# Three pairs of batches instead of two, and the down products in another order

**Profile.** One profiled execution on the slowest core, in us unless ns is written; L12 is line 12 of the kernel. 1 busy time (PEld: TensorE's weight loads), 2 busy tenths in 40 slices (PEclk: granted clock), 3 DMA queues, 4 the chain that ended last, 5 costly groups with the idle time before them and its releaser, 6 DMA issues. The chain is left out here.

```text
span 297.9 us, 5623 instructions
## 1 busy us (share of the span) xinstructions
PE 291.9 (98%) x2024; PEld 272.4 (91%) x2024; DVE 224.1 (75%) x434; ACT 175.6 (59%) x292; POOL 22.0 (7%) x38
## 2 busy tenths in 40 slices
PE   8999999999999999999999999999999999999996
PEld 7999988999899988888899998988899998899995
DVE  2899687996868798897548978898625879788445
ACT  4788536883575655874247675686315578486431
POOL 0002401000200002100000100300000000300010
PEclk9999999999999999999999999999999999999999
DMA  5997669652642556464212614765020433210001
GB/s 161 311 359 196 153 193 265 204 208 82 152 170 50 200 142 188 167 208 109 74 35 72 202 48 149 200 212 183 0 73 0 155 130 106 73 35 2 0 3 35
DMA packets 49471, 39.49 MB, mean 133 GB/s; under 512 B 17700, under 2 KB 41124, under 8 KB 49444
## 3 DMA queue, kind: packets, MB, share of 16 engines
q1 hardware_dynamic: 48772, 38.29, 42.3%
q0 software_dynamic: 256, 0.52, 0.8%
q10 hardware_dynamic: 416, 0.33, 0.3%
HBM read 34.93 MB, written 3.93 MB: 130 GB/s over the span
## 5 line engine op out<-in xcount | busy, mean ns | idle before, releaser
L1084 PE MATMUL up_gate<-hT_split,wi_split 128*128 128x256 f32 x576 | 77.3, 284 | 0.7 <-DVE prod L793 0.5
L1084 PE MATMUL up_lin<-hT_split,wi_split 128*128 128x256 f32 x576 | 77.0, 283 | 0.0
L1084 PEld LDWEIGHTS up_gate<-hT_split,wi_split 128*128 128x128 f32 x576 | 72.5, 191 | 1.6 <-DVE prod L793 0.7
L1084 PEld LDWEIGHTS up_lin<-hT_split,wi_split 128*128 128x128 f32 x576 | 72.5, 191 | 0.0
L793 DVE TENSOR_TENSOR prod<-up_lin,prod 128x512 f32<-128x512 f32 x64 | 44.0, 688 | 36.0 <-PE up_lin L1084 23.9
L555 ACT ACTIVATE prod<-up_gate 128x512 f32<-128x512 f32 x64 | 38.3, 598 | 49.4 <-PE up_gate L1084 29.8
L1114 PE MATMUL down<-wo_split,prod_split 128*128 128x512 f32 x136 | 48.8, 399 | 0.6 <-DVE prod_split L798 0.6
L559 ACT CAST prod_split<-prod 128x512 fp32r<-128x512 f32 x64 | 39.2, 613 | 10.1 <-DVE prod L793 10.1
L798 DVE TENSOR_TENSOR prod_split<-prod,prod_split 128x512 fp32r<-128x512 f32 x64 | 43.7, 683 | 1.4 <-ACT prod_split L559 0.6
L1115 PE MATMUL down<-wo_split,prod_split 128*128 128x256 f32 x144 | 40.4, 281 | 0.0
L780 DVE TENSOR_TENSOR wi_split<-raw,wi_split 128x1024 fp32r<-128x1024 f32 x32 | 38.8, 1221 | 1.0 <-ACT wi_split L544 0.8
(11 more groups left out here) (92 smaller groups left out, 319.1 us busy)
## 6 DMA issues: line engine op xcount, KB each, us to landing
raw<-in_L_cond_Wi_dram SPq DMA_DIRECT2D x32, 512.0 KB, 4.8
raw<-in_L_cond_Wo_dram SPq DMA_DIRECT2D x16, 512.0 KB, 3.8
raw<-in_L_cond_sWi_dram SPq DMA_DIRECT2D x8, 256.0 KB, 5.8
out_dram<-out_sb SPq DMA_DIRECT2D x16, 128.0 KB, 1.8
x_sb<-in_x_dram SPq DMA_DIRECT2D x7, 256.0 KB, 2.8
h_spill<-h_blocks SPq DMA_DIRECT2D x28, 64.0 KB, 1.8
hT_blocks<-h_spill SPq DMA_DIRECT2D x7, 256.0 KB, 2.5
T_blocks<-in_L_cond_T_dram SPq DMA_DIRECT2D x48, 32.0 KB, 2.0
```

The source lines that it names most:

```text
L1084: last = nc.tensor.matmul(bank[:, j, :], wi_split[m][:, net, l, c, f * P:(f + 1) * P], hT_split[:, b % 2, r, c, :], start=i == 0, stop=i = ...
```

**Starting point.**

- time, median of 3 runs (lowest to highest): 299.52 us (299.49 to 300.3)
- the profiled execution's own time: 299.76 us
- its span in the trace: 297.9 us
- TensorE (PE) busy: 291.9 us, 98%
- weight loads (PEld) busy: 272.4 us, 91%
- VectorE (DVE) busy: 224.1 us, 75%
- ScalarE (ACT) busy: 175.6 us, 59%
- DMA, mean over the span: 133 GB/s
- granted TensorE clock: 9 in all 40 slices (90% of full speed or more)

**Computes.**

```python
Tb = T[fwd_steps - 1]                                   # T: (100, 256, 256)
h = x + einsum('bij,bjk->bik', Tb, x)                   # x: (8, 256, 256), float32
def _gated_ffn(x, wi0, wi1, wo):
    return gelu(x @ wi0) * (x @ wi1) @ wo               # 256 -> 1024 -> 256
share_out = _gated_ffn(h, sWi0, sWi1, sWo)              # the same weights for all batches
expert_out = _gated_ffn(h, Wi0[label], Wi1[label], Wo[label])
gate_in = concatenate([expert_out[:, 0], share_out[:, 0]], axis=-1)
weights = softmax(relu(gate_in @ g0) @ g1, axis=-1)
out = h + expert_out * w0 + share_out * w1
```

**Patch.** The pairs become (2, 3), (4, 5) and (6, 7); batches 0 and 1 are left single, and batch 1 (`HOST`) prepares h of both 2 and 3. The lists of SyncE, ScalarE and VectorE are rearranged for it, the last batch now closes a pair, and `down_chunk` runs the 512-column products of all its blocks first and the 256-column ones after. The diff is cut to its core.

```diff
-    TURN_T2, SPLIT_2 = 2, 4
-    PAIRS = ((3, 4), (5, 6))
+    PAIRS = ((2, 3), (4, 5), (6, 7))
+    HOST = PAIRS[0][0] - 1
...
-            if b == 1:
-                return {t: [(b + 1, k)] for t, k in ((1, 0), (2, 1), (3, 2), (4, 3), (5, 4), (6, 5))}
-            if b == 2:
-                return {t: [(b + 1, k)] for t, k in ((2, 2), (3, 3), (5, 4))}
+            if b == HOST:
+                return {t: [(b + 1, k)] for t, k in ((1, 0), (2, 1), (3, 2), (4, 3), (6, 4))}
             return {t: [(b + 1, k)] for t, k in ((1, 2), (2, 3), (3, 4), (4, 5))}
...
             load_expert(1, WI_HALF1 + WO)
             load_T(2)
             load_x(2)
+            load_expert(2, WI_HALF0)
             store(0)
-            load_expert(2, WI_HALF0 + WI_HALF1 + WO[:1])
+            load_T(3)
+            load_expert(2, WI_HALF1)
+            load_x(3)
             swap_h_blocks(2)
+            load_expert(2, WO[:1])
+            load_T(4)
             load_expert(2, WO[1:])
...
+            swap_h_blocks(3)
             load_x(4)
...
             def T_hi(b):
                 act.wait_ge(T_turned, b)
+                wait(act, h_ready, b - 1)
...
-                    if b in (0, 1) and t == H_TILE + 1:
+                    if b == 0 and t == H_TILE + 1:
                         h_add(b + 1)
                         turn_h(b + 1)
                     product(g0 + t)
...
-                    if b == 1 and t == TURN_T2:
+                    if b == HOST and t == 1:
                         turn_T(2)
-                    if b == 1 and t == SPLIT_2:
                         x_lo(2)
+                    if b == HOST and t == 2:
                         T_lo(2)
-                    if b == 2 and t == 1:
+                    if b == HOST and t == 4:
+                        h_add(2)
+                        turn_h(2)
+                    if b == HOST and t == 5:
                         turn_T(3)
+                        T_lo(3)
+                    if b == HOST and t == 6:
                         x_lo(3)
...
-                if b == 2:
-                    piece_lo(3, WO[1])
-                    h_add(4)
-                    turn_h(4)
-                    hT_lo(3)
+                if b == HOST:
+                    piece_lo(2, WO[1])
+                    h_add(3)
+                    turn_h(3)
+                    hT_lo(2)
...
             def down_chunk(b, net, c, of_f=range(FC)):
...
                 for f in of_f:
                     if b == 0 and c == 0 and f % FPH == 0:
                         pe.wait_ge(piece_split[WO[f // FPH]], 2 if net == EXPERT else 1)
...
-                        nc.tensor.matmul(bank[:, :, :], hi, wo_split[:, net, :, f, :], start=f == 0, stop=False)
-                    last = nc.tensor.matmul(bank[:, 0, :], lo, wo_split[:, net, HI, f, :], start=False,
+                        nc.tensor.matmul(bank[:, :, :], rows_of(HI, f), wo_split[:, net, :, f, :], start=f == 0, stop=False)
+                for f in of_f:
+                    last = nc.tensor.matmul(bank[:, 0, :], rows_of(LO, f), wo_split[:, net, HI, f, :], start=False,
                                             stop=f == FC - 1)
...
-                    if b in (0, 1) and t == H_TILE:
+                    if b == 0 and t == H_TILE:
                         h_product(b + 1)
-                    if b == 2 and t == 3:
+                    if b == HOST and t == 3:
+                        h_product(2)
+                    if b == HOST and t == TILES - 1:
                         h_product(3)
-                    if b == 2 and t == TILES - 1:
-                        h_product(4)
```

More of the change, by code:

```diff
@@ L442, in _ @@
             load_x(2)
+            load_expert(2, WI_HALF0)
             store(0)
-            load_expert(2, WI_HALF0 + WI_HALF1 + WO[:1])
+            load_T(3)
+            load_expert(2, WI_HALF1)
+            load_x(3)
             swap_h_blocks(2)
+            load_expert(2, WO[:1])
+            load_T(4)
             load_expert(2, WO[1:])
[L447 to L452, removed]
-            load_x(4)
[L454 to L459, removed]
+            swap_h_blocks(3)
+            load_x(4)
             for a, b in PAIRS:
@@ L466, in _ @@
                     load_x(b + 2)
-                swap_h_blocks(a + 2)
-                load_expert(b + 1, WI_HALF0 + WI_HALF1)
+                if a + 2 < B:
+                    swap_h_blocks(a + 2)
+                    load_expert(b + 1, WI_HALF0 + WI_HALF1)
                 store(a)
@@ L471, in _ @@
                     swap_h_blocks(b + 2)
-                load_expert(b + 1, WO)
+                    load_expert(b + 1, WO)
                 if b + 3 < B:
@@ L475, in _ @@
                     load_x(b + 3)
-            store(B - 2)
             store(B - 1)
@@ L594, in single @@
                         prod_hi(g0 + t - 1, product_of_net(*divmod(t - 1, TPN), HI))
-                    if t == 1 and b in (1, 2, B - 1):
+                    if t == 1 and b == HOST:
                         keep_h(b)
@@ L600, in single @@
                         T_hi(1)
-                    if b == 1 and t == SPLIT_2:
+                    if b == HOST and t == 1:
                         x_hi(2)
+                    if b == HOST and t == 2:
                         T_hi(2)
-                    if b == 2 and t == 1:
+                    if b == HOST and t == 5:
+                        keep_h(2)
+                        T_hi(3)
+                    if b == HOST and t == 6:
                         x_hi(3)
[L606 to L612, removed]
-                if b == 2:
-                    piece_hi(3, WO[1])
+                if b == HOST:
+                    piece_hi(2, WO[1])
                 prod_hi(g0 + TILES - 1, product_of_net(EXPERT, TPN - 1, HI))
@@ L617, in single @@
                     piece_hi(n, k)
-                if b == 2:
-                    hT_hi(3)
+                if b == HOST:
+                    hT_hi(2)
                 copy_small(b, SHARED, 0)
-                if b == 0:
-                    hT_hi(1)
-                if b in (1, 2):
+                if b == HOST:
                     piece_hi(b + 2, 0)
[L625 to L629, removed]
+                copy_small(b, EXPERT, 0)
+                if b == HOST:
                     piece_hi(b + 2, 1)
-                    hT_hi(2 * b)
+                hT_hi((1, 3)[b])
                 warm_exp(b)
@@ L648, in pair @@
                         keep_h(b)
-                    if f == 4:
+                    if f == 4 and a + 2 < B:
                         x_hi(a + 2)
-                    if f == 5:
+                    if f == 5 and a + 2 < B:
                         T_hi(a + 2)
@@ L677, in pair @@
                     if t == 0:
-                        hT_hi(a + 2)
+                        piece_hi(b + 1, WO[0])
                         warm_exp(a)
@@ L683, in pair @@
                         prod_hi(g0 + t - 1, product_of_net(slot, t - 1, HI))
-                    if t == 2:
+                    if t == 2 and a + 2 < B:
                         keep_h(a + 2)
-                        piece_hi(b + 1, WO[0])
+                        hT_hi(a + 2)
                 piece_hi(b + 1, WO[1])
@@ L689, in pair @@
                 copy_small(b, SHARED, 0)
-                piece_hi(b + 2, 0)
-                copy_small(b, EXPERT, 0)
-                piece_hi(b + 2, 1)
                 if b + 2 < B:
+                    piece_hi(b + 2, 0)
+                if one_part(b, EXPERT):
+                    copy_row(b)
+                else:
+                    copy_small(b, EXPERT, 0)
+                if b + 2 < B:
+                    piece_hi(b + 2, 1)
                     hT_hi(b + 2)
@@ L697, in pair @@
                 softmax_exp(b)
-                copy_small(b, EXPERT, 1)
+                if not one_part(b, EXPERT):
+                    copy_small(b, EXPERT, 1)
             act.dma_start(x_sb[:, :, :], x[0:1, :, :].rearrange("o (c p) d -> p (o c) d", p=P)).then_inc(x_landed, 16)
@@ L914, in single @@
                     dve.wait_ge(g1_landed, 16)
-                if b == 2:
-                    piece_lo(3, WO[1])
-                    h_add(4)
-                    turn_h(4)
-                    hT_lo(3)
+                if b == HOST:
+                    piece_lo(2, WO[1])
+                    h_add(3)
+                    turn_h(3)
+                    hT_lo(2)
                 sum_parts(b, SHARED, 0)
                 gate_terms(b, SHARED)
-                if b == 0:
-                    hT_lo(1)
-                if b in (1, 2):
+                if b == HOST:
                     piece_lo(b + 2, 0)
@@ L927, in single @@
                     sum_parts(b, EXPERT, 0)
-                if b in (1, 2):
+                if b == 0:
+                    hT_lo(1)
+                if b == HOST:
                     piece_lo(b + 2, 1)
@@ L931, in single @@
                 gate_logits(b)
-                if b in (1, 2):
-                    hT_lo(2 * b)
+                if b == HOST:
```

(51 more changed lines are left out.)

**After the run.** Slower: a run takes 0.54% more time than it did.

| | before | after |
|---|---|---|
| time, median of 16 runs each | 299.72 us | 301.31 us (300.29 to 304.07) |
| ratio, 95% interval | | 1.0054 (1.0039 to 1.0070) |
| profiled execution's own time | 299.76 us | 302.02 us |
| its span | 297.9 us | 300.1 us |
| TensorE busy | 291.9 us | 290.0 us |

The change made the kernel slower by 0.5%, 1.6 us, though TensorE is busy 1.9 us less. The first view tells where the time went: the list of TensorE's waits in the kernel after (who waited for whom, us in total, times, longest).

A forecast was written before the change was run, and what follows sets the result against it. TensorE was taken to bound the kernel nearly everywhere. The terms -1.1 (third pair), -1.5 (down order), -1.2 (old waits) and +1.6 (new wait) summed to -2.2 us, giving 297.3 us, range 295.4 to 299.2.

The forecast's parts named there:

- The third pair takes 1.1 us out of TensorE's stream: In 14 groups, six 512-column products (1.36 us) replace twelve 256-column ones (1.44 us), taking 1.1 us from TensorE's stream.
- The down order takes 1.5 us: In the down products, 512- and 256-column couples cost 0.347 us ungrouped from alternation, instead of 0.353: about 1.5 us over 240.
- VectorE is busy about 33 us in the new host batch: In batch 1, two more splits at 1.22 us raise VectorE's 30.41 us in the old host to about 33 of 38.
- From that, 1 to 2 us of waiting before the product of h, against 1.2 us of old waits that go: Mid batch 1, TensorE waits 1 to 2 us (1.6 summed); old waits of batches 1 and 2, 0.55 and 0.62, go.
- The cause of it, a queue of work on VectorE: Before batch 1's product of h, a transposition, two splits and two weight pieces queue behind batch 0's gate: 1 to 2 us.
- The later pairs and the tail stay: After the first pair, the later pairs and the kernel's tail should stay as they are; no time change counted.
- The way to the other side, 301 us by 5 us of waits at both products of h and the first opening: VectorE falls behind throughout batch 1; TensorE waits some 5 us at both products and first pair's opening: 301 us; slower 0.09.

**Why the prediction was wrong.**

The main cause: batch 1 now has to prepare h for two batches, and that preparation is one chain of loads and hand-overs between the engines' fixed lists that ends too late at each of its links. TensorE's waits rose from 2.0 to 5.2 us, 3.2 us more, and that is more than the third pair and the down order gave. With the same three pairs and down order, but T and x of batch 2 loaded earlier, x of batch 3 in a buffer of its own and split a tile earlier, the first product of h a tile later, and the trip of batch 3's h through HBM ahead of the next T, the kernel took 297.5 us against 299.9 (ratio 0.9927, 0.9909 to 0.9945).

- *The third pair takes 1.1 us out of TensorE's stream.* Its mechanism is there: in the kernel after, the 14 groups of 512-column products of the last pair run from 231.65 to 250.71 us, 1.36 us a group as forecast. The third pair was not timed by itself.
- *The down order takes 1.5 us.* Right in direction, too large. The order alone measured 0.7 us (0.4 to 1.0). A couple takes 0.349 us instead of 0.353, not 0.347: I had priced a 512-column product among its like by the pair's groups, 0.227 us, but eight of them in a down chunk take 1.84 us, 0.230 each.
- *VectorE is busy about 33 us in the new host batch.* It was 33.8.
- *From that, 1 to 2 us of waiting before the product of h, against 1.2 us of old waits that go.* This is the term that failed. At that product TensorE waited 2.24 us, and I had looked for no other place. The old waits of batches 1 and 2 were 1.5 us by starts (0.70 and 0.78), where I had read 1.2 off the busy times. And TensorE waited 1.15 us more at the second product of h, where 0.78 had stood in the old host, 1.07 at the opening of the first pair, 0.33 at that pair's third tile and 0.42 ahead of the last expert's down products: 5.2 us against 2.0.
- *The cause of it, a queue of work on VectorE.* In part. With T and x of batch 2 loaded earlier and nothing else changed, VectorE worked through its list without a break, and TensorE still waited 0.85 us at the first product of h: that much is the queue that I had forecast at 1 to 2 us. At the second product VectorE came to x 0.63 us after ScalarE had handed it over. But the amount of work was not what made TensorE wait, since in the kernel in which no product of h waits VectorE did the same work, 33.4 us in a batch of 38.2. What I left out were the loads: T and x of batch 2 landed at about 54.5 and 55.0 us, behind four weight pieces, with ScalarE idle 1.91 us for x; x of batch 3 had to wait until h of batch 2 freed the single x buffer (issued at 66.35 us, landed at 71.94, split ready at 73.89, product at 73.95); and the trip of batch 3's h stood behind eight transfers of T. Before the change batch 1 prepared a single h, whose product came at 66.26 us, so the same late landing cost nothing.
- *The later pairs and the tail stay.* They did, nearly. The 0.56 us that TensorE had waited for the split of the last tile at the close of the last pair are now 0.42 us, at the close of the last batch: there ScalarE copies a weight piece (285.94 to 286.99 us) before it splits the last tile.
- *The way to the other side, 301 us by 5 us of waits at both products of h and the first opening.* Time, size and places came about as this sentence said (301.3 us, 5.2 us); its reason, that VectorE falls behind through the whole of batch 1, did not hold, as VectorE stood idle for loads and hand-overs in it. I gave it far too small a chance.

The sum with measured terms: -1.1 for the pair (by the trace), -0.7 for the down order, +3.2 for the waits is +1.4 us; measured +1.6. That they agree so well is in part luck, since the waits are those of one execution, the slowest of those that kept the clock; its span is 2.2 us longer than that of the profiled execution before, 0.55 of it at the start-up. In the repaired kernel 1.5 us of waits are left, 0.6 less than before, and the same sum gives -2.4 us; measured -2.2 (by the ratio) to -2.4 (by the medians). In the twelve of 16 executions that kept the clock the median was 300.80 us, 1.1 us above before; the four with a mean clock of 0.994 took 302.50 to 304.07 us, which lifts the median of all to 301.31.

Moving only the first product of h one tile later shows how a repair can fail: its wait went, the wait at the second product grew to 2.6 us, and the kernel took 302.3 us (301.0 in the six of 12 executions that kept the clock). TensorE only came sooner to data that were still on their way. Loading T and x of batch 2 earlier alone brought the data forward: 1.4 us of the first wait went, the others stayed as they were, and the kernel took 300.4 us instead of 301.3 (instead of 300.8, where the clock was kept).

**What to carry to other kernels.**

When a stage gets a second preparation to do, do not add up engine time only: write down for each load and hand-over when it can start (which buffer must be free, what stands ahead of it in the issuing queue) and compare that with when TensorE comes to its result. A wait that is removed by letting TensorE come sooner to one link can return at the next, while data that come sooner were a gain here even at a single link, so judge a repair by the chain's end. Here a second buffer for one operand, an issue order by need and two steps moved by a tile brought the changed kernel from a ratio of 1.0054 to 0.9927, some 3.8 us, twice the 1.8 us of TensorE work that the change itself saves.

**What the runs showed of the hardware.**

A wait of TensorE can cost more than its length. When only the first product of h was moved one tile later, the second one waited 2.6 us: TensorE had worked 0.19 of 2.60 us when the granted clock fell from 1.00 to a mean of 0.76 and then 0.59, that is, largely at the lower level, 1.2 of 2.4 GHz; eight 512-column products took 2.97 us instead of 1.84, 1.1 us lost on them alone. The Trainium skill, "TensorE: Matmul & The Clock Gate", section "Part 1: The HAM clock gate", has the two levels and that idleness leads to the lower one; the trace agrees. It did not happen in every execution. By their mean clock of 0.994 or less it was six of 12 here, four of 16 of the changed kernel, two of six with the early loads besides, and five of 12 with x in a buffer of its own and the trip of h behind T (longest waits in their profiles, by the distance of starts: 2.6, 2.2, 2.5 and 1.8 us). With the early loads alone (1.1 us) it was none of 12, and in the kernel with all the repairs (1.0 us) none of six.

The same load takes very different times to land. In the changed kernel loads of x (256 KB) landed between 2.7 and 6.7 us after their issue; the one that counted, x of batch 3, took 5.6. The Trainium skill, "DMA: Bandwidth & Descriptors", section "Latency and other measured facts", says that access to HBM takes longer under load; the trace agrees in direction: the busy share of the DMA engines was 0.86 while x of batch 3 was under way, and 0.47 to 0.59 during the three fastest loads of x past the start-up (2.7 to 3.0 us). Not every load fits: x of batch 2 took 4.2 us at a share of 0.46, 1.8 of them to be issued. No run varied the load on purpose, so the cause is not shown.
